# Two moved query blocks: joint square transfers for rows 2 and 3, 24 transfers per step in place of 32

**Profiler page.** One profiled execution on the slowest core, in us unless ns is written; L12 is line 12 of the kernel. 1 busy time (PEld: TensorE's weight loads), 2 busy tenths in 40 slices (PEclk: granted clock), 3 DMA queues, 4 the chain that ended last, 5 costly groups with the idle time before them and its releaser, 6 DMA issues.

```text
span 1385.4 us, 23611 instructions
## 1 busy us (share of the span) xinstructions
PE 1294.4 (93%) x7632; PEld 1231.9 (89%) x7632; DVE 1034.8 (75%) x2266; ACT 898.5 (65%) x2024; POOL 799.3 (58%) x616
## 2 busy tenths in 40 slices
PE   7699999999989999999999999999999999999996
PEld 7589988999889998899988999899988899888885
DVE  6677788678867787777877777787687777877772
ACT  4566666667666676567656766676667666666663
POOL 2166564666646666476655757466574665744444
PEclk9999999999999999999999999999999999999998
DMA  5555546564476544754556555555555555465443
GB/s 154 143 141 157 155 125 187 155 185 125 118 204 173 146 129 133 201 166 134 148 149 188 147 147 149 156 171 158 150 158 161 154 154 145 141 180 139 116 123 95
DMA packets 140825, 209.84 MB, mean 151 GB/s; under 512 B 29088, under 2 KB 85408, under 8 KB 140704
## 3 DMA queue, kind: packets, MB, share of 16 engines
q1 hardware_dynamic: 108512, 160.78, 42.0%
q10 hardware_dynamic: 32192, 47.54, 12.0%
HBM read 57.21 MB, written 37.75 MB: 69 GB/s over the span
## 4 chain that ended last, share of the span: by engine, by line
PE 34%; DVE 25%; SPq 20%; POOL 8%; issue 5%; DMA 4%; ACT 3%; POOLq 0%; ACTq 0%
SPq L279 19%; DVE quads L790 12%; DVE prob L761 7%; PE ps_s L425 6%; PE ps_s L427 6%; PE ps_s L426 6%; POOL pt_lo L404 4%; PE ps_y L425 4%; PE ps_s L433 3%; PE ps_y L427 3%; PE ps_y L426 3%; POOL phi_lo L386 3%; DVE pt_lo L783 2%; DMA prob<-quads 2%; DMA xc<-x 2%
## 5 line engine op out<-in xcount | busy, mean ns | idle before, releaser
L404 POOL TENSOR_TENSOR pt_lo<-prob,pt_hi 128x512 fp32r<-128x512 f32 x432 | 555.9, 1292 | 437.0 <-ACT pt_hi L700 436.1
L761 DVE TENSOR_SCALAR_CACHE_REDUCE prob<-ps_s 128x768 f32<-128x768 f32 x432 | 407.1, 947 | 148.1 <-POOL pt_lo L404 75.3
L624 ACT ACTIVATE prob<-prob,neg_max 128x768 f32<-128x768 f32 x432 | 401.9, 930 | 23.0 <-DVE neg_max L767 21.4
L425 PE MATMUL ps_y<-pt_hi,g 128*128 128x384 f32 x864 | 333.5, 386 | 46.8 <-POOL pt_lo L404 20.7
L700 ACT ACTIVATE pt_hi<-prob 128x512 fp32r<-128x512 f32 x432 | 271.1, 628 | 131.2 <-DMA prob<-quads 128.4
L696 ACT ACTIVATE pt_hi<-ps_t 128x256 fp32r<-128x256 f32 x432 | 164.1, 380 | 272.4 <-PE ps_t L547 163.4
L425 PE MATMUL ps_s<-phi_hi,th_hi 128*128 128x384 f32 x864 | 299.6, 347 | 12.0 <-DVE prob L761 10.6
L427 PE MATMUL ps_y<-pt_hi,g 128*128 128x384 f32 x864 | 296.0, 343 | 0.0
L426 PE MATMUL ps_y<-pt_lo,g 128*128 128x384 f32 x864 | 295.6, 342 | 0.0
L426 PE MATMUL ps_s<-phi_lo,th_hi 128*128 128x384 f32 x864 | 292.1, 338 | 0.0
L427 PE MATMUL ps_s<-phi_hi,th_lo 128*128 128x384 f32 x864 | 291.5, 337 | 0.0
(11 more groups left out here) (90 smaller groups left out, 1350.6 us busy)
## 6 DMA issues: line engine op xcount, KB each, us to landing
prob<-quads SPq DMA_DIRECT2D x1152, 72.0 KB, 2.1
prob<-quads ACTq DMA_DIRECT2D x384, 72.0 KB, 2.2
xc<-x SPq DMA_DIRECT2D x48, 384.0 KB, 5.6
g_rows<-g_stage SPq DMA_DIRECT2D x48, 384.0 KB, 4.0
g<-g_rows SPq DMA_DIRECT2D x48, 384.0 KB, 5.3
res<-x SPq DMA_DIRECT2D x48, 384.0 KB, 3.7
out<-res ACTq DMA_DIRECT2D x47, 384.0 KB, 5.7
out<-res ACTq DMA_DIRECT2D x2, 192.0 KB, 1.9
```

Source lines behind the costliest of these rows:

```text
L404: nc.gpsimd.tensor_tensor(ring_moved(pt_lo, k), moved_pair(s, k), ring_moved(pt_hi, k).bitcast(F32), ALU.subtract).then_inc(lo0_ready, 1)
L425: nc.tensor.matmul(dst, w_pair[0], x_pair[0], start=begin, stop=False)
L624: nc.scalar.activation(prob[:, s % 2, q, cols], prob[:, s % 2, q, cols], ACT.Exp, bias=neg_max[:, s % 2, q:q + 1], accum_out=part_sum[:, s ...
L761: nc.vector.tensor_scalar(prob[:, s % 2, q, part * 2 * UNIT:(part + 1) * 2 * UNIT].rearrange("p (u c) -> p u c", u=2), ps_s[:, at:at + 2, ...
```

**Old kernel.**

| what | value |
| --- | --- |
| time, median of 3 | 1389.07 us |
| the profiled execution's own time | 1387.29 us |
| its span | 1385.4 us |
| TensorE matmul busy | 1294.4 us, 93% |
| VectorE busy | 1034.8 us, 75% |
| ScalarE busy | 898.5 us, 65% |
| GpSimd busy | 799.3 us, 58% |
| mean DMA rate | 151 GB/s |
| transfers `prob<-quads`, sync engine | 1152 of 72 KB, 24 per step |
| transfers `prob<-quads`, ScalarE | 384 of 72 KB, 8 per step |

**Computes.**

```python
x_theta = conv1x1(x, w1, b1); x_phi = conv1x1(x, w2, b2); x_g = conv1x1(x, w3, b3)   # (8, 128, 48, 48)
x_g     = x_g.reshape(B, -1, 128)          # plain reshape of the memory, (8, 2304, 128)
x_theta = x_theta.reshape(B, -1, 128)
x_phi   = x_phi.reshape(B, 128, -1)
att = softmax(einsum('bnc,bcm->bnm', x_theta, x_phi), axis=-1)     # (8, 2304, 2304)
y   = einsum('bnm,bmc->bnc', att, x_g).reshape(B, 128, H, W)
out = x + conv1x1(y, w4, b4)
```

**Patch.** Rows 0 and 1 of the square grid of block 0 go as before, one transfer per square column, 8 in all, by the sync engine after block 0 is turned. Rows 2 and 3 go for both blocks together, one transfer of 144 KB for each row and column, 8 in all, by the sync engine after both blocks are turned. ScalarE issues rows 0 and 1 of block 1, 8 transfers at the same ticks as before. The bytes are the same. The loads of `g` for the next image, of which two stood between the two blocks' moves in the last step of an image, now stand one before and one after the joint transfers.

```diff
+    ALONE = 2
-    MOVES = MOVED * QUADS * QUADS
+    MOVES = (QUADS + ALONE) * QUADS
...
-    MOVE_AT = {max(TURN_AT) + 2: [(0, 2), (0, 3)]} | {max(TURN_AT) + 3 + i: [divmod(i + 2, 2)] for i in range(6)}
-    MOVE_AT = {t: [(r, QUADS // 2 + b % 2) for r, b in MOVE_AT[t]] for t in MOVE_AT}
+    MOVE_AT = {max(TURN_AT) + 2: [(0, 0), (0, 1)]} | {max(TURN_AT) + 3 + i: [divmod(i + 2, QUADS)] for i in range(6)}
...
-            def move_squares(steps_before, s, q):
-                sp.wait_ge(span_turned, MOVED * PARTS * steps_before + (q + 1) * PARTS)
-                for r in range(QUADS):
-                    for b in range(QUADS if q == 0 else QUADS // 2):
-                        sp.dma_start(prob[b * QUAD:(b + 1) * QUAD, s % 2, q, r * BLOCKS * QUAD:(r + 1) * BLOCKS * QUAD],
-                                     quads[r * QUAD:(r + 1) * QUAD, q, b, :, :].rearrange("p t a -> p (t a)")
-                                     ).then_inc(block_moved, 16)
+            def move_first(steps_before, s):
+                sp.wait_ge(span_turned, MOVED * PARTS * steps_before + PARTS)
+                for r in range(ALONE):
+                    for b in range(QUADS):
+                        sp.dma_start(prob[b * QUAD:(b + 1) * QUAD, s % 2, 0, r * BLOCKS * QUAD:(r + 1) * BLOCKS * QUAD],
+                                     quads[r * QUAD:(r + 1) * QUAD, 0, b, :, :].rearrange("p t a -> p (t a)")
+                                     ).then_inc(block_moved, 16)
+            def move_both(steps_before, s):
+                sp.wait_ge(span_turned, MOVED * PARTS * (steps_before + 1))
+                for r in range(ALONE, QUADS):
+                    for b in range(QUADS):
+                        sp.dma_start(prob[b * QUAD:(b + 1) * QUAD, s % 2, 0:MOVED, r * BLOCKS * QUAD:(r + 1) * BLOCKS * QUAD],
+                                     quads[r * QUAD:(r + 1) * QUAD, :, b, :, :].rearrange("p q t a -> p q (t a)")
+                                     ).then_inc(block_moved, 16)
...
-                    for q in range(MOVED):
-                        if q and s == STEPS - 1:
-                            load_g(n + 1, 0)
-                            load_g(n + 1, 1)
-                        move_squares(STEPS * n + s + 1, (s + 1) % STEPS, q)
+                    move_first(STEPS * n + s + 1, (s + 1) % STEPS)
+                    if s == STEPS - 1:
+                        load_g(n + 1, 0)
+                    move_both(STEPS * n + s + 1, (s + 1) % STEPS)
+                    if s == STEPS - 1:
+                        load_g(n + 1, 1)
```

More of the change, by code:

```diff
@@ L89, in nonlocal_block @@
     TURN_AT = {4 + q * PARTS + k: (q, k) for q in range(MOVED) for k in range(PARTS)}
-    MOVES = MOVED * QUADS * QUADS
+    ALONE = 2
+    MOVES = (QUADS + ALONE) * QUADS
     X_AT = (3, 5)
-    MOVE_AT = {max(TURN_AT) + 2: [(0, 2), (0, 3)]} | {max(TURN_AT) + 3 + i: [divmod(i + 2, 2)] for i in range(6)}
-    MOVE_AT = {t: [(r, QUADS // 2 + b % 2) for r, b in MOVE_AT[t]] for t in MOVE_AT}
-    assert sum(MOVE_AT.values(), []) == [(r, QUADS // 2 + b) for r in range(QUADS) for b in range(2)] and max(MOVE_AT) < BLOCKS
+    MOVE_AT = {max(TURN_AT) + 2: [(0, 0), (0, 1)]} | {max(TURN_AT) + 3 + i: [divmod(i + 2, QUADS)] for i in range(6)}
+    assert sum(MOVE_AT.values(), []) == [(r, b) for r in range(ALONE) for b in range(QUADS)] and max(MOVE_AT) < BLOCKS
     FIRST_PROJ = [(c, part) for c in range(STEPS)
@@ L322, in _ @@
                 load_g(0, part, first=True)
-            for q in range(MOVED):
-                move_squares(0, 0, q)
+            move_first(0, 0)
+            move_both(0, 0)
             def step(n, s, first=False, last=False):
```

**Estimate beforehand.** TensorE, busy for 93% of the span, was taken as the bound, with only its 91 us of gaps to win from. A third of 44 to 68 us, 15 to 23 us, was counted as saved: 1370 us, range 1350 to 1391.

**After the run.** Faster: a run takes 1.6% less time than it did.

| kernel | median of 4 | range | ratio to before, 95% interval |
| --- | --- | --- | --- |
| before | 1390.09 us | 1389.06 to 1391.65 | |
| after | 1367.54 us | 1367.09 to 1368.65 | 0.9838 [0.9821, 0.9855] |

The change saves 22.5 us. The profiled execution of after took 1367.27 us, its span is 1365.5 us; the two profiled executions are 20.0 us apart, so tables from traces add up to that and not to 22.5.

What follows compares the result with a forecast made beforehand.

Steps and rivals of the forecast that it cites:

- the sync engine's issuing ended the moves: Sync engine before the change: 16 transfers left once both blocks are turned, 0.71 us each, 11.34 us in all.
- A joint issue costs nearly what a single one does: Sync engine's queue: 144 KB costs nearly the same as 72 KB, so 8 joint transfers are out by about 665.5.
- ScalarE's last transfer then ends the moves, landing 2.1 us after its issue: End of the moves: ScalarE's last issue begins at 668.1, ends by 669.3, and lands 2.1 us later at 671.4.
- The moves end 1.3 us earlier, up to 2 us: End of the moves in a step: 671.4 in place of 672.7, about 2 us earlier where ScalarE is itself early.
- ScalarE's wait shrinks by 44 to 68 us, of which a third reaches the end: ScalarE's 128.4 us wait, 34 of 48 steps: 1.3 to 2 us saved each, a third counted, 15 to 23 us.
- VectorE's wait of 75.3 us for GpSimd as a route: VectorE's copy of scores waits 75.3 us for the GpSimd pass, taken as a way the saving reaches TensorE.
- The other side, 1.4 us per joint issue and 1400 us: Sync engine's queue: a joint transfer costs twice as much, 0.3 us more per step, about 1400 us; chance of slower 0.17.

**Why the prediction was right, and which of its steps missed.**

The main cause: before, the sync engine's issuing ended the moves. After both moved blocks were turned it still had 16 transfers to issue, which took 10.5 us in a short step (one without projections), with the DMA engines only 66% busy; now 8 joint issues of twice the size take 5.5 us and the DMA engines are 98% busy. With the joint transfers alone split in two again, everything else as changed, the kernel took 1384.7 us, so that 1.38 of the 1.62% gained are the joining; ScalarE's wait for the moved blocks went from 94.3 us back to 129.3 us. Putting all transfers behind the turn, 16 joint ones on the sync engine and none on ScalarE, gave 1406.5 us: few issues don't help where they all come late.

The time came out 2.5 us from the 1370 us forecast. The cause was right; the closeness is luck, as the bullets show.

- **A joint issue costs nearly what a single one does.** Right. The medians are 591 ns for 72 KB and 612 ns for 144 KB, and 8 joint issues took 5.36 us in a short step, where 5.7 had been forecast.
- **ScalarE's last transfer then ends the moves, landing 2.1 us after its issue.** This step failed in its size. ScalarE's transfers are mostly the last (60.0 of the 94.3 us of the wait end with them), but their median landing rose from 2.2 to 3.6 us, as the DMA engines are now full. The forecast also added the 2.1 us to the end of that issue (669.3), while the trace counts a landing from the issue's start (668.1). That its 671.4 was near the 671.1 at which this transfer landed before the change is luck, as it took 3.0 us; after the change, in the same step, it took 5.4.

  With half the bytes of the joint transfers left out and every issue kept, the median landing fell to 2.3 us, the wait to 38.5 us and the time to 1355.2 us. In the first two steps of an image, where time can be won, the moves then ended 2.4 to 2.7 us earlier: there bytes in flight end the moves after the change, not issues. In the steps of 26.7 and 29.5 us they ended only 0.4 us earlier; there ScalarE's last issue, 9 us after the turn, holds them, as forecast (with ScalarE's eight transfers issued at two ticks it came 3.7 us earlier in the steps of 26.7 us, and the moves ended 2.9 us earlier), and it costs nothing.

  The Trainium skill's page "DMA: Bandwidth & Descriptors", section "Issuing engines are not separate DMA queues", says that transfers started by several engines interleave on the same 16 DMA engines, and that starting them from several saves only the issuing time. The trace agrees: ScalarE's own transfers slowed from 2.2 to 3.6 us when the sync engine's grew. The section adds that this issuing time "is usually small relative to the DMA itself"; for 72 KB here it was not, as 0.6 us per issue left the DMA engines idle for a third of the time, and here the measurement decides.
- **The moves end 1.3 us earlier, up to 2 us.** Measured, the time from the turn to ScalarE's start fell from 12.9 to 11.9 us in the median of the 34 steps that wait, 1.0 us; 1.7 us in the short step measured above. The forecast had been read from a step of 26.7 us, and in that very step the time grew by 0.9 us (12.8 to 13.7), since there the DMA share is 1.00 for 10 us. It costs nothing, because that step is 26.7 us with or without moves.
- **ScalarE's wait shrinks by 44 to 68 us, of which a third reaches the end.** Both factors were off and made up for each other. The wait shrank by 34.1 us, and 22.5 us were gained, two thirds; a third of 34.1 us would have been 11 us. "A third" had no row behind it. What decides is the step: those of 30.1 (the second of two), 26.7 and 29.5 us don't shrink even with every move left out (1351.8 us), so that nothing is won there. The gain lies in the short steps without projections and in the one after them. That the moves' end, the exponentials, the turn and the next issues form a loop in those steps, so that what is won at the queue shortens the step, is argued from the order of the work; no run tests the loop itself.
- **VectorE's wait of 75.3 us for GpSimd as a route.** Wrong. It is 75.3 us after the change too, and 74.1 us with no moves at all; it doesn't come from the moves. The gain shows in TensorE's gaps, 91.0 to 73.4 us, above all ahead of the weighing matmuls' weight loads (their waits without a releaser that the trace shows fell from 55.0 to 33.6 us).
- **The other side, 1.4 us per joint issue and 1400 us.** It didn't come: at 612 ns against 591 an issue's time hardly rose with its rows.

**What to carry to other kernels.**

In this kernel the DMA engines were two thirds busy while a queue issued without a pause, and that queue was the limit; where a trace shows the same, joining transfers is worth trying. Look at the DMA share of that stretch alone, and expect the landings to grow as it nears 1. Count only the issues that are left after the last thing they wait for, and take the worth of each microsecond from a run without the transfers, which shows at once in which steps anything can be won. Don't read a forecast from one step before knowing that this step can shrink. Transfers issued by a computing engine were cheap here when spread between its instructions, and dear in a row.

**What the runs showed of the hardware that was not expected.**

An issue of 144 KB in 2 x 32 rows took the sync engine 612 ns in the median, one of 72 KB in 32 rows 591 ns. Moving 8 transfers of ScalarE from seven ticks into two cost 82 us over the kernel after (1449.2 to 1367.5 us): four issues in a row held ScalarE for 3.44 us, and the waits of the two instructions behind them grew from 101.7 to 162.2 us and from 3.4 to 80.1 us in all. With it TensorE's mean granted clock fell from 0.994 to 0.972, and its matmuls took 28.7 us more in all. ScalarE's transfers of 72 KB landed in 2.2 us in the median before, with a DMA share of 0.66 in the stretch looked at, and in 3.6 us after, with 0.98 in the same place.
